# Routing of the last three elements behind expert tiles, gathers four tiles ahead, and two lower weight blocks on GpSimd, in a fused attention and expert kernel

## The chip, the cores and the metric

One core of a Trainium2 chip runs the whole program. The metric is the device time of one execution in microseconds. Three runs of the kernel before took 828.64, 829.43 and 830.14, median 829.43.

## What is computed

The input is x, 16 elements of 256 tokens of 256 features, and a context of the same shape. First a gated cross attention with 16 heads of 16 features, then a gated layer of 8 experts of which each token uses the best two:

```python
x = x + tanh(g_xattn[0]) * xattn(layernorm(x), ctx, ctx, Wq, bq, Wk, bk, Wv, bv)
x = x + tanh(g_ffn[0]) * ffn(layernorm(x), router, gate, up, down)
...
probs = softmax(x @ router)                       # 8 experts
weights, indices = top_k(probs, 2)
norm_weights = softmax(weights)
fuse = silu(x @ gate[e]) * (x @ up[e])            # 256 -> 512 features
out = sum over the two experts of norm_weights * (fuse @ down[e])
```

## The kernel before, in words

**Attention steps.** The first part goes through the 16 elements in a software pipeline. A step (`one(Step(i, c))`, c the element) has 16 places h, one for each head. In a step TensorE, VectorE, ScalarE, GpSimd (POOL) and SyncE (SP) work on several elements at once: `prep` (c + 3) is projected, `nxt` (c + 1) has its maxima found, `step` (c) its heads, `post` (c - 1) is gated, added to x and normed, `late` (c - 2) is turned and multiplied with the router, `route` (c - 3) is routed. So the last step with heads is B - 1 = 15, which routes element 12, and elements 13, 14 and 15 are routed in the steps B, B + 1 and B + 2 (16 to 18).

**Routing** of an element is, on VectorE, the top logit and the differences (place 0), 15 short operations that choose two experts (places 2 to 9), three for the weights (12, 13) and some ten that work out slots in a table (15); on ScalarE an exp at place 1 and one at place 11; on TensorE five short matmuls for the ranks (place 14); on POOL four indirect DMAs that write table entries to DRAM (`expert_rows`, L674).

**Expert tiles.** The table groups token rows by expert. 71 tiles of 128 rows follow, eight to a `turn`. For a tile SP loads the row numbers (`info`, L526), POOL gathers the rows (`gather`, L597) into one of four buffers, `AHEAD` = 3 tiles ahead, TensorE turns them (L1324), ScalarE and VectorE split them into a leading and a lower part (`rows_out`, L734 and L1261), TensorE does twelve gate and up matmuls (L1521), ScalarE silu (L839), VectorE the product (L1270), TensorE turns it (L1540) and does the down matmuls of the tile before (L1531), VectorE weighs (L1277), and POOL adds the result to the output rows with an indirect DMA (`scatter`, L687). In POOL's queue of tile n the gather of tile n + 3 stands ahead of the scatter of tile n.

**The plan.** Which expert and rows a tile has is worked out on VectorE in two parts. `early_plan` makes tiles 0 to 15 from the counts of elements 0 to 11, whose 12 x 512 entries are sure to fill these; it stands in step B - 1 at place 7. The late plan (`late_counts`, `late_experts`, `late_plan`) needs all 16 elements and stands in tiles 5, 6 and 7.

**Weights.** The gate and up weights are split in 16 blocks of 128x1024 into a leading part (ScalarE, L784, at the places of `HI_AT`) and a lower part (`lower_part`, L379, VectorE, at the places of `LO_AT`). TensorE waits for all of them ahead of tile 0. The down weights (`load_down`, L507, four loads of 1 MB) are loaded by SP in step B - 1, behind the write of x1 of element 14, and wanted in tile 1.

**Memory.** Buffers of the expert tiles lie over those of the attention: `rows_hi` over x1 of the even elements, so that ScalarE's first `rows_out` waits for element 14's x1 to be written and its norm to be done (`xn_ready`).

**What is moved in the order before.** In step B - 1 POOL adds x to element 14 (L637), norms it (L619 to L628), and then issues the gathers of tiles 0 to 2 (`early_gathers`) and the table writes of element 12. Step B runs whole ahead of tile 0, with the table writes of element 13 at its end. Steps B + 1 and B + 2 are cut up into tiles 0 to 5, element 14's table writes behind scatter 2 and element 15's behind scatter 5.

## Time and profile before

| | |
|---|---|
| median of three runs | 829.43 us |
| the profiled execution's own time | 836.34 us |
| its span (first to last instruction) | 834.6 us |
| TensorE busy | 734.1 us, 88% of the span |
| VectorE, ScalarE, GpSimd busy | 469.9, 424.3, 380.0 us |
| mean granted TensorE clock | 0.951 of full |
| step B - 1 begins / tile 0's matmuls begin / tile 9's | about 401 / 434.20 / 500.03 us |

The profile is of one execution. Its columns: an operation is named by line, engine, kind, and output<-input; "x4" is a count; what stands after an arrow in brackets is what the engine waited for. A window row gives the stretch, its length, then busy time and count of PE (TensorE matmuls), PEld (weight loads), DVE (VectorE), ACT (ScalarE), POOL (GpSimd), then the granted TensorE clock, the mean share of the 16 DMA engines and GB/s. All times are from the span's start.

### The profile page before, as it was taken

To read this page: it belongs to the slowest core of one execution; us is meant where nothing else is said; L and a number is where in the kernel's file an instruction comes from. 1 tells how busy PE (TensorE), PEld (TensorE's weight loads), DVE (VectorE), ACT (ScalarE), POOL (GpSimd) and SP (SyncE) were. 2 spreads that over 40 slices of the span, in tenths; PEclk is the share of its full clock that TensorE was granted. 3 is DMA by queue.
4 is the path that set the end of the run, shared out by engine and by line. 5 is a ranking of instruction groups with operands and counts; after the bars stand their busy time and mean duration, and the time that the engine had idled before them with its cause. 6 is when DMAs were issued, how large, how long until landed. Compare 5 with 4: busy or idle time off the path is not lost.

```text
span 834.6 us, 17681 instructions
## 1 busy us (share of the span) xinstructions
PE 734.1 (88%) x4806; PEld 552.4 (66%) x4807; DVE 469.9 (56%) x1488; ACT 424.3 (51%) x758; POOL 380.0 (46%) x419
## 2 busy tenths in 40 slices
PE   3379999989898999988759779999999999999996
PEld 2256666556566666644347658888888887888884
DVE  4167889979797999988875442222223232222221
ACT  2228888958687888886835313232323222222221
POOL 4422333545354554434373544444444444444452
PEclk9689999999899999998859889999999999999999
DMA  4477888987778877773193333333333333333232
GB/s 133 134 185 209 233 240 237 140 200 153 174 185 178 175 178 193 188 188 101 39 255 50 29 36 52 51 51 51 50 50 50 50 48 50 48 52 48 45 58 32
DMA packets 84998, 96.41 MB, mean 116 GB/s; under 512 B 21104, under 2 KB 72304, under 8 KB 84944
## 3 DMA queue, kind: packets, MB, share of 16 engines
q1 hardware_dynamic: 68976, 77.06, 38.0%
q0 software_dynamic: 15680, 18.69, 15.0%
q8 instruction: 27, 0.44, 0.3%
q14 instruction: 27, 0.22, 0.2%
q10 hardware_dynamic: 288, 0.00, 0.0%
HBM read 64.83 MB, written 30.88 MB: 115 GB/s over the span
## 4 chain that ended last, share of the span: by engine, by line
PE 61%; issue 9%; ACT 8%; DMA 7%; DVE 6%; POOL 2%; SPq 1%; another core or an unknown queue 0%; POOLq 0%; ACTq 0%; DVEq 0%
PE bank L1521 22%; PE bank L1531 14%; ACT work L769 4%; PE bank L1335 4%; PE bank L1394 4%; PE bank L1342 4%; DMA work<-split_k 4%; PE bank L1540 3%; PE bank L1357 3%; PE bank L1371 3%; DMA rows_in<-normed_rows,row_info 2%; ACT work L791 2%; PE bank L1324 2%; DVE maxes L1071 1%; DMA out_rows<-y_sb,row_info 1%
## 5 line engine op out<-in xcount | busy, mean ns | idle before, releaser
L1071 DVE TENSOR_REDUCE maxes<-bank 128x2 f32<-128x512 f32 x256 | 172.7, 678 | 45.8 <-PE bank L1371 43.5
L687 POOL DMA_INDIRECT out_rows<-y_sb,row_info x71 | 112.5, 1584 | 179.4 <-DVE y_sb L1277 159.0
L791 ACT ACTIVATE work<-bank 128x512 f32<-128x512 f32 x256 | 152.8, 603 | 66.6 <-PE bank L1394 60.8
L1270 DVE TENSOR_TENSOR silu<-silu,bank 128x512 f32<-128x512 f32 x71 | 48.9, 688 | 183.6 <-PE bank L1521 178.4
L1531 PE MATMUL bank<-w_dn,hid_t 128*128 x568 | 137.8, 387 | 0.8 <-ACT hid_t L846 0.8
L1521 PE MATMUL bank<-hi,rows_hi 128*128 x284 | 118.0, 416 | 4.7 <-issue 4.6
L1371 PE MATMUL bank<-work 96*128 96x256 bf16 x512 | 101.2, 280 | 22.1 <-DMA work<-split_k 12.9
L1531 PEld LDWEIGHTS bank<-w_dn,hid_t 128*128 128x128 f32 x568 | 104.8, 195 | 12.7 <-issue 1.0
L1521 PE MATMUL bank<-hi,rows_lo 128*128 x284 | 112.0, 394 | 0.0
L1521 PE MATMUL bank<-w_lo,rows_hi 128*128 x284 | 111.7, 393 | 0.0
L1394 PE MATMUL bank<-work 112*128 112x256 bf16 x512 | 101.0, 280 | 9.4 <-ACT work L791 9.3
L846 ACT COPY hid_t<-bank 128x512 f32<-128x512 f32 x71 | 41.6, 586 | 130.4 <-PE bank L1540 130.4
L614 POOL TENSOR_TENSOR work<-work 128x512 bf16<-128x512 f32 x32 | 37.0, 1156 | 121.2 <-ACT work L754 117.4
L597 POOL DMA_INDIRECT rows_in<-normed_rows,row_info x71 | 71.6, 1009 | 21.6 <-issue 20.4
L1394 PEld LDWEIGHTS bank<-work 112*128 112x128 bf16 x512 | 42.8, 101 | 53.4 <-issue 18.7
L1335 PE MATMUL bank<-work 128*128 128x256 f32 x256 | 75.1, 426 | 1.6 <-ACT work L830 1.6
L1277 DVE TENSOR_SCALAR y_sb<-bank,row_info 128x256 f32<-128x256 f32 x71 | 34.4, 484 | 70.6 <-DMA out_rows<-y_sb,row_info 46.3
L1371 PEld LDWEIGHTS bank<-work 96*128 96x128 bf16 x512 | 46.3, 99 | 41.9 <-DVE maxes L1071 17.1
L839 ACT ACTIVATE silu<-bank 128x512 f32<-128x512 f32 x71 | 42.5, 598 | 61.9 <-PE bank L1521 61.0
L674 POOL DMA_INDIRECT expert_rows<-entry,slots x64 | 64.1, 1002 | 19.6 <-issue 19.2
L1357 PE MATMUL bank<-work 128*32 128x256 f32 x1024 | 72.4, 397 | 0.6 <-ACT work L791 0.6
L734 ACT CAST rows_hi<-bank 128x256 fp32r<-128x256 f32 x71 | 26.4, 372 | 81.5 <-PE bank L1324 81.5
(147 smaller groups left out, 1132.3 us busy)
## 6 DMA issues: line engine op xcount, KB each, us to landing
work<-in_x SPq DMA_DIRECT2D x32, 256.0 KB, 6.3
work<-in_ctx_t SPq DMA_DIRECT2D x32, 256.0 KB, 5.0
split_k<-work SPq DMA_DIRECT2D x16, 384.0 KB, 3.5
split_q<-work SPq DMA_DIRECT2D x16, 384.0 KB, 4.5
work<-split_q SPq DMA_DIRECT2D x32, 192.0 KB, 3.6
work<-split_k SPq DMA_DIRECT2D x32, 192.0 KB, 4.1
work<-split_q SPq DMA_DIRECT2D x32, 128.0 KB, 3.6
work<-split_k SPq DMA_DIRECT2D x32, 128.0 KB, 4.0
```

The costliest lines, as they stand in the source:

```text
L597: nc.gpsimd.indirect_dma_start(out=rows_in[k][:, :], out_offset=None, in_=rows_from(normed, number), in_offset=bass.IndirectOffsetOnAxis(a ...
L674: nc.gpsimd.indirect_dma_start(out=table[:, :], out_offset=bass.IndirectOffsetOnAxis(ap=slots[k][:, n:n + 1], axis=0), in_=entry[k][:, n, ...
L687: nc.gpsimd.indirect_dma_start(out=rows_from(out, number), out_offset=bass.IndirectOffsetOnAxis(ap=row_info[w][:, 0:1].bitcast(U32), axis= ...
L791: nc.scalar.activation(probs[h % NPROB], st_bank[h % 2][:, :], ACT.Exp, scale=float(HD) ** -0.5).then_inc(exp_done, 1)
L1071: nc.vector.tensor_reduce(maxes[:, v // 8, (v // 4) % 2, 2 * (v % 4):2 * (v % 4) + 2], s_bank[v % 2][:, :].rearrange("p (h s) -> p h s", h ...
L1270: nc.vector.tensor_tensor(silu[n % 2][:, :], silu[n % 2][:, :], gu_bank[n % 2][1][:, :], ALU.mult).then_inc(hid_ready, 1)
L1335: i = nc.tensor.matmul(to[:, c * S:(c + 1) * S], w_qk[t][:, dt, c, :], of[:, dt, :], start=dt == 0, stop=dt == DT - 1)
L1357: i = nc.tensor.matmul(pv_bank[STRIP * s:STRIP * (s + 1), (g % 2) * S:(g % 2 + 1) * S], v_aug[el.turn()][:, kt, h, :], probs[h % NPROB][:, ...
L1371: i = nc.tensor.matmul(s_bank[v % 2][:, (h - h0) * S:(h - h0 + 1) * S], q_st[k][0:KROWS, h, j * P:(j + 1) * P], k_st[k][0:KROWS, h, :], st ...
L1394: i = nc.tensor.matmul(st_bank[h % 2][:, kt * S:(kt + 1) * S], k_st[k][0:KROWS + MAXROWS, h, kt * P:(kt + 1) * P], q_st[k][0:KROWS + MAXRO ...
L1521: i = nc.tensor.matmul(gu_bank[n % 2][g][:, :], rows[n % 2][:, dt, :], w[:, bass.ds(expert * F, F)], start=dt == 0 and m == 0, stop=dt == ...
L1531: i = nc.tensor.matmul(bank[4][:, 0:D], hid_t[n % 2][:, ft, :], w_dn[:, ft, bass.ds(expert * D, D)], start=ft == 0, stop=ft == FT - 1)
```

## The change

1. `AHEAD` is 4: four early gathers, and in tile n the gather of tile n + 4.
2. `one` gets a parameter `kept`: "route" leaves the routing of a step alone, "rest" all but the routing. In step B - 1 the choices of element 12 stay (VectorE's places 0 to 11, and ScalarE's exp), its weights, slots, ranks and table writes go into tile 0. Step B's heads and norm of element 15 stay ahead of the tiles or beside tile 0, its routing of element 13 goes into tiles 1 to 3. Elements 14 and 15 follow in tiles 3 to 6 and 6 to 9. The table writes of elements 12, 13, 14 and 15 stand behind scatters 0, 3, 6 and 9. The turning of the normed rows of elements 14 and 15 (L1478) goes into tiles 1 and 4, their router matmuls into tiles 2 and 5, and the late plan into tiles 9 to 11.
3. The early plan moves from place 7 to place 1 of step B - 1, and POOL's early gathers to the start of that step.
4. Lower blocks 10 and 11 are made by POOL (`POOL_LO`), between the early gathers and the addition of x to element 14. VectorE has two fewer.
5. Elements 13, 14 and 15 use other PSUM banks for their turned rows and logits (`xn_bank`, `logits_at`). `y_sb` lies over the residual of element 15 and no longer over normed rows, and the wait for `xn_out` in tile 1 goes. ScalarE and VectorE have their second turn written out.

```diff
-        AHEAD = 3
+        AHEAD = 4
...
-        y_sb = [sb(f"y_sb{k}", [P, D]) for k in range(2)]
+        sb("first_normed", [P, QT, D])
         silu = [sb(f"silu{k}", [P, F]) for k in range(2)]
         hid_t = [sb(f"hid_t{k}", [P, FT, P]) for k in range(2)]
-        sb("first_residual", [P, QT, D])
         rows_lo = [sb(f"rows_lo{k}", [P, DT, P], F32R) for k in range(2)]
+        y_sb = [sb(f"y_sb{k}", [P, D]) for k in range(2)]
...
-                 (B - 1, 2): (8,), (B - 1, 4): (9,), (B - 1, 7): (10,), (B - 1, 9): (11,),
+                 (B - 1, 2): (8,), (B - 1, 4): (9,),
                  (B - 1, 13): (12,), (B - 1, 15): (13,), (B, 8): (14,), (B, 9): (15,)}
+        POOL_LO = (10, 11)
...
+                if kept == "route":
+                    step = lead = prep = post = NOWHERE
+                if kept == "rest":
+                    route = NOWHERE
+                if isinstance(step.i, int) and step.c == B - 1:
+                    early_gathers()
+                    for n in POOL_LO:
+                        pool.wait_ge(hi_ready, n + 1)
+                        lower_part(nc.gpsimd, n).then_inc(pool_lo_ready, 1)
...
-                if isinstance(step.i, int) and step.c == B - 1:
-                    early_gathers()
...
             steps(pool, one)
+            one(Step(0, B - 1), "rest")
+            one(Step(0, B), "rest")
...
-                    if first and n == 2:
-                        one(Step(0, B + 1))
-                    if first and n == 5:
-                        one(Step(0, B + 2))
+                    if isinstance(i, int) and U * i + n in (0, 3, 6, 9):
+                        one(Step(0, B - 1 + (U * i + n) // 3), "route")
...
-            one(Step(0, B + 1), (1,))
+            one(Step(0, B - 1), range(11))
+            one(Step(0, B - 1), range(11, H), "rest")
+            one(Step(0, B), (3, 4), "rest")
+            act.wait_ge(x1_out[0], 16 * B // 2)
+            act.wait_ge(xn_ready, QT * (B - 1))
+            rows_out(0, 0)
+            one(Step(0, B - 1), (11,), "route")
+            one(Step(0, B), (1,), "route")
...
-                    if isinstance(step.i, int) and step.c == B - 1 and h == 7:
+                    if isinstance(step.i, int) and step.c == B - 1 and h == 1:
                         early_plan()
...
+                    if isinstance(number, int) and number in (0, 3, 6, 9):
+                        if number == 0:
+                            one(Step(0, B - 1), (12, 13), "route")
+                        one(Step(0, B - 1 + number // 3), (15,), "route")
+                        if 0 < number < 9:
+                            one(Step(0, B + number // 3), (0,), "route")
+                    if isinstance(number, int) and number in (1, 4, 7):
+                        one(Step(0, B + number // 3), range(2, 10), "route")
+                    if isinstance(number, int) and number in (2, 5, 8):
+                        one(Step(0, B + number // 3), (12, 13), "route")
...
             pe.wait_ge(hi_ready, PIECES)
-            pe.wait_ge(lo_ready, PIECES)
+            pe.wait_ge(lo_ready, PIECES - len(POOL_LO))
+            pe.wait_ge(pool_lo_ready, len(POOL_LO))
```

**POOL's queue from the table writes of element 11 on** (`expert_rows` table writes, `rows_in` gathers, `out_rows` scatters, `w_lo` lower blocks; L637 and L660 add x). Before:

```order
L674 DMA expert_rows<-entry,slots 33792x2 x4
L637 TENSOR_TENSOR work<-work 128x256 x2
L619 TENSOR_TENSOR rstd<-mv,minus_half 128x2
L621 TENSOR_TENSOR shift<-mv,rstd 128x2
L628 TENSOR_SCALAR work<-work,rstd,shift 128x256 x2
L597 DMA rows_in<-normed_rows,row_info 128x256 x3
L674 DMA expert_rows<-entry,slots 33792x2 x4
```

Now:

```order
L695 DMA expert_rows<-entry,slots 33792x2 x4
L611 DMA rows_in<-normed_rows,row_info 128x256 x4
L392 TENSOR_TENSOR w_lo<-w_gu,hi 128x1024 x2
L660 TENSOR_TENSOR work<-work 128x256 x2
L642 TENSOR_TENSOR rstd<-mv,minus_half 128x2
L644 TENSOR_TENSOR shift<-mv,rstd 128x2
L651 TENSOR_SCALAR work<-work,rstd,shift 128x256 x2
```

The gathers and two new blocks have moved ahead of element 14's addition and norm, and the table writes of element 12 are gone from here.

**POOL's queue in the tiles.** Before, from scatter 2 on:

```order
L687 DMA out_rows<-y_sb,row_info 3072x256
L674 DMA expert_rows<-entry,slots 33792x2 x4
L597 DMA rows_in<-normed_rows,row_info 128x256
L687 DMA out_rows<-y_sb,row_info 3072x256
L597 DMA rows_in<-normed_rows,row_info 128x256
```

Now, from the gather of tile 4 on:

```order
L611 DMA rows_in<-normed_rows,row_info 128x256
L710 DMA out_rows<-y_sb,row_info 3072x256
L695 DMA expert_rows<-entry,slots 33792x2 x4
L611 DMA rows_in<-normed_rows,row_info 128x256
L710 DMA out_rows<-y_sb,row_info 3072x256
```

A set of table writes stands behind scatter 0 and again behind 3, 6 and 9, where there were sets behind 2 and 5; the gather behind scatter n is that of tile n + 5, where it was n + 4.

**VectorE around tile 0's first rows** (`rows_lo` is the lower part of the gathered rows, `den` to `mv` the tail of an element, `lg` its logits). Now:

```order
L928 TENSOR_SCALAR mv<-mv 128x2
L392 TENSOR_TENSOR w_lo<-w_gu,hi 128x1024 x3
L1287 TENSOR_TENSOR rows_lo<-bank,rows_hi 128x256
L953 RECIPROCAL den<-bank 128x16
L963 SCALAR_TENSOR_TENSOR work<-bank,tanh_g,den 128x256
L953 RECIPROCAL den<-bank 128x16
L963 SCALAR_TENSOR_TENSOR work<-bank,tanh_g,den 128x256
L1161 TENSOR_TENSOR work<-work 128x256 x2
```

Before, the tail of element 15 and element 13's slots stood ahead of `rows_lo`:

```order
L379 TENSOR_TENSOR w_lo<-w_gu,hi 128x1024
L922 RECIPROCAL den<-bank 128x16
L932 SCALAR_TENSOR_TENSOR work<-bank,tanh_g,den 128x256
L922 RECIPROCAL den<-bank 128x16
L932 SCALAR_TENSOR_TENSOR work<-bank,tanh_g,den 128x256
L1135 TENSOR_TENSOR work<-work 128x256 x2
```

and after seventeen more rows:

```order
L1055 TENSOR_SCALAR token_f<-token_f 128x2
L1261 TENSOR_TENSOR rows_lo<-bank,rows_hi 128x256
L955 TENSOR_REDUCE top_lg<-bank 128x2
L960 TENSOR_TENSOR lg<-bank,top_lg 128x16
L1270 TENSOR_TENSOR silu<-silu,bank 128x512
```

Now element 15's tail follows `rows_lo` and lies in tile 0, ahead of element 13's logits.

## Rows read from the trace of the kernel before

**Rows 1.** Windows, tile by tile (us; busy, count in brackets; clock, DMA share, GB/s)

```profile
434.20:440.97 6.77, 6.13 (x23) 4.67 (x24) 2.02 (x8) 2.81 (x5) 5.29 (x7) 0.70 0.85 94
440.97:447.15 6.18, 6.18 (x41) 5.38 (x40) 3.50 (x15) 2.43 (x6) 0.59 (x1) 1.00 0.23 42
...
452.28:458.22 5.94, 5.59 (x29) 4.27 (x28) 3.37 (x20) 4.40 (x7) 2.58 (x2) 1.00 0.29 44
...
463.58:476.07 12.49, 7.31 (x32) 5.64 (x29) 2.02 (x7) 4.33 (x6) 5.23 (x5) 0.73 0.44 33
...
486.70:500.03 13.33, 7.28 (x26) 5.60 (x27) 3.77 (x12) 1.52 (x3) 5.82 (x5) 0.74 0.37 31
...
500.03:541.10 41.07, 40.54 (x206) 34.05 (x205) 12.00 (x24) 12.45 (x24) 20.67 (x16) 1.00 0.33 51
```

**Rows 2.** Chain of waits, 418 to 520: start us, us, what

```profile
423.24 6.99 DMA rows_in<-normed_rows,row_info
...
465.81 5.90 DMA rows_in<-normed_rows,row_info
...
489.63 6.10 DMA rows_in<-normed_rows,row_info
...
500.28 2.76 PE bank L1521 x12
```

**Rows 3.** Timeline of POOL: start us, us, operation, idle before it

```profile
415.78 1.42 POOL L637 TENSOR_TENSOR work<-work 128x256 f32<-128x256 f32 x2 [7.92 <-DVE work L932]
...
421.04 2.02 POOL L628 TENSOR_SCALAR work<-work,rstd,shift 128x256 f32<-128x256 f32 x2 [0.30 <-POOL shift L621]
...
482.38 1.59 POOL L687 DMA_INDIRECT out_rows<-y_sb,row_info  x1 [2.27 <-DVE y_sb L1277]
484.28 0.97 POOL L674 DMA_INDIRECT expert_rows<-entry,slots  x1 [0.30 <-issue]
```

**Rows 4.** Timeline of DVE around the hand-over

```profile
406.80 0.17 DVE L1176 TENSOR_SCALAR cum_a<-prefer 128x8 f32<-128x8 f32 x1
...
411.82 0.17 DVE L1214 CAST plan_row<-t_row 128x16 int32<-128x16 f32 x1
...
418.03 1.22 DVE L379 TENSOR_TENSOR w_lo<-w_gu,hi 128x1024 fp32r<-128x1024 f32 x1
...
427.88 0.25 DVE L922 RECIPROCAL den<-bank 128x16 f32<-128x16 f32 x1
...
431.69 0.22 DVE L901 TENSOR_SCALAR mv<-mv 128x2 f32<-128x2 f32 x1
...
439.20 0.69 DVE L1270 TENSOR_TENSOR silu<-silu,bank 128x512 f32<-128x512 f32 x1 [4.41 <-PE bank L1521]
```

**Rows 5.** Timeline of the SP queue: the transfers it issues

```profile
413.01 2.62 SPq L526 DMA_DIRECT2D row_info<-expert_rows  x3
```

**Rows 6.** DMA issues by tile: KB each, median us to landing

```profile
row_info<-expert_rows SPq DMA_DIRECT2D x71, 1.0 KB, 1.7
```

**Rows 7.** Window after the table entries of element 11 were issued

```profile
408.00:411.00 3.00, 1.65 (x14) 1.15 (x12) 2.59 (x16) 2.95 (x5) 0.00 (x0) 1.00 0.01 0
```

**Rows 8.** Groups by line and shape: two-input operations on POOL

```profile
L614 POOL TENSOR_TENSOR work<-work 128x512 bf16<-128x512 f32 x32 | 37.0, 1156 | 121.2 <-ACT work L754 117.4 <-issue 3.8
...
L637 POOL TENSOR_TENSOR work<-work 128x256 f32<-128x256 f32 x30 | 21.8, 729 | 47.8 <-DVE work L932 47.5 <-issue 0.3
```

**Rows 9.** Page, groups of instructions: rounding of gathered rows on ACT

```profile
L734 ACT CAST rows_hi<-bank 128x256 fp32r<-128x256 f32 x71 | 26.4, 372 | 81.5 <-PE bank L1324 81.5
```

**Rows 10.** Timeline of ACT in tile 0

```profile
435.05 1.28 ACT L839 ACT_TABLE_LOAD   x1
437.16 0.60 ACT L839 ACTIVATE silu<-bank 128x512 f32<-128x512 f32 x1 [0.82 <-PE bank L1521]
```

**Rows 11.** Line L507 (down weights), time from issue to landing

```profile
L507 SPq DMA_DIRECT2D w_dn<-in_w_down x4: 389/1129/3140, 418.3 to 422.0; - x4
...
DMA to landing us min/median/max: 6.9/10.6/17.6
```

More of the change, by code:

```diff
@@ L339, in steps @@
                     one(Step(i, FIRST + c))
-            for c in range(LAST + 1, B + 1):
+            for c in range(LAST + 1, B - 1):
                 one(Step(0, c))
@@ L536, in _ @@
             steps(sp, one)
-            one(Step(0, B + 1))
+            for c in range(B - 1, B + 2):
+                one(Step(0, c))
             for n in range(NW, EARLY_TILES):
@@ L735, in rows_out, with one @@
                                ).then_inc(rows_hi_sb, 1)
-            def one(step, places=range(H)):
+            def one(step, places=range(H), kept="all"):
                 nxt, prep, lead, post, late, route = (step.to(1), step.to(3), step.to(4), step.to(-1), step.to(-2),
                                                       step.to(-3))
+                if kept == "route":
+                    step = nxt = prep = lead = post = late = NOWHERE
+                if kept == "rest":
+                    route = NOWHERE
                 def first_part(j):
@@ L901, in norm_stats, with one @@
                 nc.vector.tensor_scalar(mv_of[:, :, 1], mv_of[:, :, 1], EPS, None, ALU.add).then_inc(done, 1)
-            def one(step, places=range(H)):
+            def one(step, places=range(H), kept="all"):
                 nxt, prep, lead, post, late, route = (step.to(1), step.to(3), step.to(4), step.to(-1), step.to(-2),
                                                       step.to(-3))
+                if kept == "route":
+                    step = nxt = prep = lead = post = late = NOWHERE
+                if kept == "rest":
+                    route = NOWHERE
                 def project_rest(j):
@@ L1305, in turn @@
                         late_experts()
-                    if first and n == 7:
+                    if isinstance(number, int) and number == 11:
                         late_plan()
+            one(Step(0, B - 1), range(12))
+            one(Step(0, B - 1), range(12, H), "rest")
+            one(Step(0, B), (8, 9), "rest")
             rows_out(0, 0)
-            one(Step(0, B + 1), (0,))
+            one(Step(0, B), (10, 11, 13, 14), "rest")
+            one(Step(0, B), (0,), "route")
             turn(0, True, False)
-            with dve.Fori(1, TURNS - 1) as i:
+            turn(1, False, False)
@@ L1313, in _ @@
+            with dve.Fori(2, TURNS - 1) as i:
                 turn(i, False, False)
@@ L1326, in rows_in_t, with one @@
                 i.then_inc(rows_ps, 1)
-            def one(step, places=range(H)):
+            def one(step, places=range(H), kept="all"):
                 nxt, prep, lead, post, late, route = (step.to(1), step.to(3), step.to(4), step.to(-1), step.to(-2),
                                                       step.to(-3))
+                if kept == "route":
+                    step = nxt = prep = lead = post = late = NOWHERE
+                if kept == "rest":
+                    route = NOWHERE
                 def project_heads(t, c, of, to):
@@ L1454, in one @@
                         maxima_t(nxt, 0)
-                    if isinstance(step.i, int) and step.c == B and h == 10:
-                        rows_in_t(0, 0, 16)
                     if lead.live() and h == 13:
@@ L1499, in one @@
                         pe.wait_ge(r_w_in, 16)
[L1500 removed]
+                        to = logits_at(late)
                         for j in range(QT):
```

103 lines of the change are left out of this document (48 added, 55 removed).

## The prediction

> **What bounds the kernel now.** I read the windows cut at the tile starts first. From the tenth tile on the kernel is steady: eight tiles take 41.07 us, 5.13 each, and TensorE works in 40.54 of them [rows 1]. Nothing in the change touches that stretch, so the gain or loss lies before 500. There the first nine tiles (0 to 8, from 434.20 to 500.03) are uneven: tiles 5 and 8 take 12.49 and 13.33, with a granted clock of 0.73 and 0.74 (part of each at 1.2 instead of 2.4 GHz), where all steady ones have 1.00. From the start of tile 1 to the start of tile 9 59.06 us pass where eight steady tiles would take 41.07: 18.0 us of excess.
>
> The chain of waits says what the two long tiles wait for: gathers of rows, issued at 465.81 and 489.63, that land 5.90 and 6.10 later; a third stands ahead of tile 0, issued at 423.24 and landed after 6.99 [rows 2]. POOL's timeline says why they were issued late: scatter 5 at 482.38, then the four table writes of element 15 from 484.28, and only then the gather [rows 2, 3]. The gather ahead of tile 0 stands behind the norm of element 14, which ends at 421.04 + 2.02 = 423.06 [rows 3].
>
> **The hand-over, step by step.** The change puts four gathers and two lower weight blocks in POOL's queue ahead of the addition of x for element 14. When can the gathers start? On VectorE the early plan runs from 406.80 to 411.82 + 0.17, so 5.2 us [rows 4]; it now starts ahead of element 12's choices and two lower blocks, some 4.7 us earlier, and ends about 407.3. SP issued the first row info at 413.01, 1.0 after the plan [rows 5], and such a transfer lands 1.7 later [rows 6]. But SP also waits for the table entries of element 11. The DMA engines' share is 0.01 from 408 to 411 [rows 7], so these have landed by then; I take 410.5. That gives: info issued at 411.3, landed at 413.0, and four gathers at 1.3 each (four table writes fill 484.28 to 489.63 [rows 2, 3]) until 418.2.
>
> Then the two lower blocks, 128x1024 f32 each. No such operation stands in the trace on POOL. The nearest rows are 729 ns for 128x256 and 1156 ns for 128x512 [rows 8]: a straight line gives 2.0 us for 1024, four times the shorter 2.9. I take 2.2, nearer to the first because the longer shape is the nearer one; both: 4.4, until 422.6. The Trainium skill (GPSIMD Engine Reference, section 3.1 on elementwise cycle accounting) speaks against the move: a two-input operation on 2048 f32 takes 4497 ns there, 1.96 times VectorE's, so an estimate of 2.25 us a block; by it the sum would be 0.1 later. No row here shows the operation itself. On VectorE a block takes 1.13 to 1.22 [rows 4], and the two taken off it save 2.3; they are no gain, since the addition that stood at 415.78 behind VectorE's heads of element 14 could start at 413.5 now and waits in POOL's queue instead. It takes 1.42 [rows 3] and, after a gap of 0.1, ends at 424.1; before, it ended at 417.20.
>
> From that addition the path is as before: statistics, one lower block, POOL's norm, 417.20 to 423.06, so 5.9 [rows 3]. The three later lower blocks of VectorE (3.4) run beside the norm. ScalarE may write the rounded rows only after the norm (they lie over x1), 0.37 [rows 9], VectorE the rest of them, about the same. Tile 0 starts at 424.1 + 5.9 + 0.9 = 430.9, against 434.20: 3.3 earlier. The gathers have landed long before, and TensorE had its part of element 15's heads done by 423.24, when the chain turned to the gather [rows 2].
>
> Tile 0 itself gets longer. Behind its rounding VectorE now has the whole tail of element 15, in the trace 427.88 to 431.69 + 0.22, 3.7 without the three routing operations in between [rows 4], then the logits of element 13 (0.4). ScalarE waits for those with an exp, loads the silu table, 1.28, and runs silu, 0.60 [rows 10]. So silu ends at tile start + 6.4 and, with the product (0.69) and 1.1 from its end to the next tile's start (439.20 + 0.69 to 440.97), tile 0 takes 8.1 where it took 6.77 [rows 1, 4]. Tile 1 starts at 439.0: 2.0 earlier.
>
> **The down weights.** SP issues their four loads behind the write of x1 of element 14, which waits for the addition. Before, the first load stood at 418.3, 1.1 after the addition, the last at 422.0, landing 17.6 later at 439.6 [rows 11]: 21.3 from first issue to last landing. Now the first is issued at 425.2. With the same 21.3 they land at 446.5; tile 1 wants them behind its twelve first matmuls (2.76) and two transposes [rows 2], 3.0 after its start, so at 442.0, and would wait 4.5. The low end is the median landing of 10.6 for the last one, 439.5 and no wait. The gathers and eight table writes that shared the engines then are gone, so I take the middle, 2.2.
>
> **The tiles after.** What routing costs between tiles I read from rows without a gather wait: tile 1, with logits and ranks, 6.18, so 1.05; tile 3, with the exp and its two table loads, 5.94, so 0.8 [rows 1]. Tiles 5 and 8 account for 15.6 of the 18.0; what is left, 0.6, lies in tiles 2, 4, 6 and 7 and goes with the late plan, which only moves (to tiles 10 to 12). The change has two of the first kind (2.1), two of the second (1.6), that 0.6, and one set of ranks alone and two sets of transposes, no more than tile 1's excess together (1.1): 5.4.
>
> The gather waits: the gather issued at 489.63 landed at 495.73, 9.0 after tile 8 began at 486.70, and was wanted 3.0 after: a wait of 6.0. Four ahead, a set stands one tile earlier against the tile that wants its rows: the same wait less 5.13, so 0.9, and up to 0.3 more where tile 7 was itself lengthened. So each of the four sets (behind tiles 0, 3, 6, 9) leaves 1.2 less what routing adds to the two tiles between: 0.2 twice, where logits and ranks stand there, then 1.1 and 0.9, together 2.4. POOL has room: a gather, 1.3, and a scatter, 1.9, per tile and 5.4 for a set [rows 2, 3] make 15.0 in three tiles of 15.4. Excess after: 5.4 + 2.4 = 7.8 for 18.0: gain 10.2. Three edits I cost at nothing: the turn written out instead of looped (steady tiles keep TensorE busy to 98.7%), the other banks for normed rows (they take a wait for VectorE out of the last step, where TensorE is ahead anyway), and the products' buffers laid elsewhere, over the residual of element 15, which is added before.
>
> **Sum**: 2.0 - 2.2 + 10.2 = 10.0 us less. The profiled execution took 836.34 (span 834.6), which would become 826.3; it is 6.9 above the median of 829.43, and I assume the waits are as long in the unprofiled ones: **819.4 us**.
>
> **Rivals.**
> - **The down weights decide** (0.2). They land after the full 21.3, tile 1 waits 4.5, and the clock falls as it did in tile 5, whose excess of 7.4 is 2.3 more than its wait (471.71, landed, less 466.58, wanted): 819.4 + 2.3 + 2.3 = 824.0. For it: the same requests in the same queue. Against: less traffic beside them.
> - **No new waits** (0.22). Weights in time and the gathers land in 4 instead of 6: 819.4 - 2.2 - 2.4 = 814.8.
> - **POOL's queue decides, slower** (0.08). Place: the gather behind each set of table writes. Instead of two sets the tiles now carry four. The waits may total 2.4 + 10.0 = 12.4 before nothing is gained, 3.1 a set with the clock's share. Were they 6.2 with 2.3 of clock each, as now, they made 34 instead of 2.4: 851. That needs a landing of 11 instead of 6 after issue; the longest seen is 6.99, under full DMA load [rows 2].
> - **It doesn't do what it says** (0.04). The hand-over does not move since the lower blocks take 2.9 and the info comes at 413 as before, 3.0 later in all, the weights follow, and each gather wait is 1.8 longer: 10.0 - 3.0 - 7.2 leaves 829.2, no change.
>
> The forecast has 0.46. I take a range of 812.5 to 826: below, no waits and a start 2.1 earlier still (info at once, blocks at 2.0); above, the weights' rival with the clock low in one gather wait too. A measurement of this kernel tells 0.2% (1.7 us) from no change. Faster 0.88, same 0.04, slower 0.08.
>
> **What would show it.** Tile 0 starts some 3 us earlier after a gap in TensorE from about 421, with POOL's two blocks in it. Tiles 5 and 8 are at 5 to 6.5 at full clock. The down matmuls of tile 0 stand behind 0 to 4.5 us of idle. The forecast is wrong if a tile behind table writes again takes over 8 us, if the lower blocks take over 3 us, or if tile 1 starts after 441.

## The result, and the profile after

The changed kernel took **827.47 us** in the median of 20 runs (821.08 to 835.25), the kernel before 830.72 (826.06 to 834.59) on the same chip: ratio **0.9935**, 95% interval 0.9912 to 0.9958. That is 3.25 us less by the medians, where 10.0 were forecast; the median lies above the range's upper end of 826. The ratio leaves out four of the 20 runs of the changed kernel (833.65 to 835.25), which count as slow; the two medians over all runs stand at 0.9961. Measured twice more, the ratio was 0.9996 (0.9967 to 1.0025) and 0.9958 (0.9925 to 0.9991), so the gain is between none and 0.9%.

The profiled execution took 822.6 us with a span of 820.8, where the span before was 834.6. Most of these 13.8 us are not the change's: the row at which ScalarE begins element 15's exps stands at 400.30 before and at 390.93 after, 9.4 earlier, and nothing that was changed lies ahead of it. In the eleven further profiles of the experiments, alike up to there, it stands between 398.2 and 407.4. The attention part itself takes a different time from one execution to the next. Its granted clock is a part of that: from 60 us to that exp it was 0.98 in this profile and 0.94 in that of e5, the latest at 407.4, but 0.97 both in that of before and in that of e4 (399.3), so it doesn't account for all. Everything below is therefore counted from that exp on: 434.3 us before, 429.9 after.

Windows of the changed kernel, tile by tile, from the first gate matmul of tile 0 (423.02); columns as in [rows 1]:

```profile
423.02:431.13 8.11, 5.79 (x19) 4.36 (x19) 5.33 (x24) 2.91 (x5) 2.00 (x4) 0.71 1.10 345
431.13:438.05 6.92, 6.92 (x30) 5.80 (x31) 2.35 (x12) 1.16 (x4) 1.05 (x1) 0.79 0.16 54
438.05:444.21 6.16, 6.16 (x42) 5.35 (x41) 4.03 (x18) 2.61 (x6) 4.49 (x4) 1.00 0.22 24
...
466.73:473.36 6.63, 5.58 (x29) 4.26 (x28) 3.95 (x23) 4.81 (x7) 4.28 (x4) 1.00 0.40 60
...
484.54:491.43 6.89, 5.41 (x27) 4.30 (x27) 3.44 (x22) 1.32 (x3) 1.99 (x3) 1.00 0.52 49
...
501.68:511.59 9.91, 6.58 (x30) 5.17 (x28) 1.91 (x4) 1.56 (x3) 5.97 (x6) 0.88 0.41 41
511.59:552.70 41.11, 40.58 (x202) 33.96 (x201) 11.32 (x24) 12.46 (x24) 21.34 (x17) 0.99 0.35 53
```

The 12 to 13 us tiles of [rows 1] are gone. In their place many tiles take 6.1 to 6.9, from the third on at full clock, and one, tile 13, takes 9.91, with a clock of 0.88. The gather of tile 14's rows that it waits for is the first piece of the chain of waits between 408 and 515; the timeline of TensorE shows the same wait from the other side:

```profile
502.72 5.23 DMA rows_in<-normed_rows,row_info
```

```profile
507.99 0.44 PE L1351 MATMUL bank<-ident,rows_in 128*128 128x128 f32 x2 [3.33 <-DMA rows_in<-normed_rows,row_info]
```

It answers to the gathers of 465.81 and 489.63 in [rows 2]: still a gather issued right behind four table writes, now the set behind scatter 9. The prediction had named a tile of over 8 us behind table writes as a sign that it is wrong.

The hand-over, in POOL's timeline, against [rows 3]:

```profile
404.45 0.99 POOL L611 DMA_INDIRECT rows_in<-normed_rows,row_info  x1 [6.75 <-DMA row_info<-expert_rows]
...
409.23 4.68 POOL L392 TENSOR_TENSOR w_lo<-w_gu,hi 128x1024 fp32r<-128x1024 f32 x2
413.85 1.41 POOL L660 TENSOR_TENSOR work<-work 128x256 f32<-128x256 f32 x2
417.68 1.63 POOL L642 TENSOR_TENSOR rstd<-mv,minus_half 128x2 f32<-128x2 f32 x1 [2.42 <-DVE mv L928]
419.39 0.52 POOL L644 TENSOR_TENSOR shift<-mv,rstd 128x2 f32<-128x2 f32 x1
420.22 1.75 POOL L651 TENSOR_SCALAR work<-work,rstd,shift 128x256 f32<-128x256 f32 x2 [0.30 <-POOL shift L644]
```

and TensorE, which stands idle for 9.27 us ahead of its first gate matmul. The granted clock is 0.50 in the whole stretch from 411 to 423.02, so it had fallen before this gap began (at 413.75):

```profile
423.02 0.79 PE L1554 MATMUL bank<-hi,rows_hi 128*128 x1 [9.27 <-DVE rows_lo L1287]
```

The down weights, against [rows 11]: issued from 415.8 to 418.4, all landed 12.0 us after the last issue, 430.4; tile 1, which wants them, begins at 431.13.

```profile
DMA to landing us min/median/max: 5.6/9.2/12.0
```

### The profile page after: what moved, and what is told of

Its sections match the earlier page's. It is cut to its first block and busy times, and to the rows that moved or that the text cites. A ratio compares the mean times of both kernels' runs of the same rounds, so it can differ in the third digit from the quotient of the medians.

```text
span 820.8 us, 17657 instructions
## 1 busy us (share of the span) xinstructions
PE 729.5 (89%) x4806; PEld 548.9 (67%) x4807; DVE 467.2 (57%) x1486; ACT 429.4 (52%) x762; POOL 385.6 (47%) x421
## 5 line engine op out<-in xcount | busy, mean ns | idle before, releaser
L1564 PE MATMUL bank<-w_dn,hid_t 128*128 x568 | 135.3, 381 | 0.8 <-ACT hid_t L867 0.8
L1564 PEld LDWEIGHTS bank<-w_dn,hid_t 128*128 128x128 f32 x568 | 102.8, 191 | 12.2 <-issue 1.0
L1425 PE MATMUL bank<-work 112*128 112x256 bf16 x512 | 101.3, 281 | 10.7 <-ACT work L816 10.2
L637 POOL TENSOR_TENSOR work<-work 128x512 bf16<-128x512 f32 x32 | 37.0, 1158 | 113.4 <-ACT work L779 109.4
L1366 PE MATMUL bank<-work 128*128 128x256 f32 x256 | 72.7, 414 | 1.6 <-ACT work L851 1.6
L1554 PEld LDWEIGHTS bank<-hi,rows_hi 128*128 128x128 f32 x284 | 54.5, 192 | 27.0 <-issue 17.7
```

What stands on the lines that cost most here:

```text
L1366: i = nc.tensor.matmul(to[:, c * S:(c + 1) * S], w_qk[t][:, dt, c, :], of[:, dt, :], start=dt == 0, stop=dt == DT - 1)
L1425: i = nc.tensor.matmul(st_bank[h % 2][:, kt * S:(kt + 1) * S], k_st[k][0:KROWS + MAXROWS, h, kt * P:(kt + 1) * P], q_st[k][0:KROWS + MAXRO ...
L1554: i = nc.tensor.matmul(gu_bank[n % 2][g][:, :], rows[n % 2][:, dt, :], w[:, bass.ds(expert * F, F)], start=dt == 0 and m == 0, stop=dt == ...
L1564: i = nc.tensor.matmul(bank[4][:, 0:D], hid_t[n % 2][:, ft, :], w_dn[:, ft, bass.ds(expert * D, D)], start=ft == 0, stop=ft == FT - 1)
```

## The experiments

Eleven runs follow, two of them of the changed kernel as it is. Each trace is cut at the exp that begins element 15 (E), the first gate matmul of tile 0, the product of tile 0 (silu times up, on VectorE), the product of tile 14 and the end. "Excess" is the time from the product of tile 0 to that of tile 14 less fourteen steady tiles of 5.13 [rows 1]. All in us, from one profile each; the ratio is to the kernel before on the same chip, over 5 to 16 runs of each kernel. What is said below to last "from product to product" goes by the tile whose product begins it.

| kernel | E to tile 0 | to its product | excess | E to end | ratio (95%) |
|---|---|---|---|---|---|
| before | 33.9 | 5.0 | 17.7 | 434.3 | 1 |
| changed | 32.1 | 6.1 | 14.2 | 429.9 | 0.9935 (0.9912 to 0.9958) |
| changed, second | 32.8 | 6.1 | 16.4 | 432.4 | 0.9996 (0.9967 to 1.0025) |
| changed, third | 32.6 | 6.1 | 17.6 | 433.4 | 0.9958 (0.9925 to 0.9991) |
| e1 lower blocks back | 28.2 | 6.1 | 21.1 | 432.4 | 0.9942 (0.9907 to 0.9976) |
| e2 gather ahead of the writes | 32.2 | 6.1 | 18.2 | 436.0 | 1.0002 (0.9970 to 1.0034) |
| e3 before, four ahead | 33.4 | 5.3 | 8.7 | 424.8 | 0.9896 (0.9860 to 0.9931) |
| e4 changed, three ahead | 31.0 | 6.1 | 36.2 | 450.8 | 1.0195 (1.0139 to 1.0250) |
| e5 changed, writes spread | 32.4 | 6.1 | 6.9 | 423.6 | 0.9841 (0.9794 to 0.9889) |
| e6 = e5 and e1 | 28.1 | 6.1 | 6.9 | 419.3 | 0.9799 (0.9748 to 0.9850) |
| e7 = e3, writes spread | 33.5 | 5.4 | 2.8 | 419.3 | 0.9808 (0.9762 to 0.9854) |
| e8 = e6, addition on VectorE | 25.5 | 6.1 | 6.9 | 416.7 | 0.9787 (0.9739 to 0.9835) |
| e9 = e6, blocks behind the norm | 29.7 | 5.4 | 5.8 | 419.4 | one run, 825.76 us |

### The changed kernel again (twice)

No edit.

> The changed kernel as it is, a second time, beside the next three on one chip. If most of the 13.8 us between the two profiled executions were luck of the clock before the last step (9.4 of them had passed when element 15's exps began), this profile again shows the regions of the change alike: about 32 us from the first exp of element 15 to the first gate matmul of tile 0, and 14 us of excess over steady tiles in the tiles 1 to 14, while the time up to element 15 differs by several us from run to run. Ratio to the kernel before 0.991 to 0.996. Rival: the 9.4 us belong to the change in some way not seen; then the time up to element 15 is again near 391 and not near 400.

Element 15's first exp stood at 402.1 and 401.0: the 390.9 of the first profile was the chance of one execution, and the rival falls. The hand-over came out alike three times (32.1, 32.8, 32.6). The tiles did not: which gather waits pull the clock down with them differs, so the excess went from 14.2 to 16.4 and 17.6, where 14 was expected. The second ratio lies above the forecast band of 0.991 to 0.996. The third measurement was expected so:

> The changed kernel once more, for the size of the result: the first measurement gave 0.9935 (0.9912 to 0.9958), the second 0.9996 (0.9967 to 1.0025). Theory (the change gains 0.8 to 2 us ahead of tile 0, and gains or loses with how many of its gather waits turn into a stretch at the lower clock: excess of 14 to 16 us where before has 17.8): between 0.991 and 0.999. Rival (one of the two was a chip's own): outside of that.

Its ratio is 0.9958, inside; its excess of 17.6 is above the 14 to 16 expected. The chips or the occasions differ by some tenths of a per cent; what can be said is 0.9935 to 0.9996, a gain of at most 1%.

The second profile shows best what ends a tile's wait. Its chain of waits behind the set of tile 9:

```profile
497.58 1.62 DMA out_rows<-y_sb,row_info
...
499.51 1.00 POOL rows_in L611
500.52 4.95 issue
...
505.67 3.82 DMA out_rows<-y_sb,row_info
...
510.28 4.63 DMA out_rows<-y_sb,row_info
...
514.94 0.59 POOL expert_rows L695
...
517.23 6.39 DMA rows_in<-normed_rows,row_info
```

Scatter 7 is issued at 497.58, behind a set of writes and a gather, and scatter 8 not before 505.67, since a scatter waits until the one before it has landed. That wait is in the kernel's own text, before and after (`scatter`, L708 of the changed kernel):

```python
pool.wait_ge(y_out, 16 * number)
```

Scatter 8 takes 3.82 to land, and scatter 9 goes out at 510.28. Behind its issue POOL goes on to the four writes of the last set (the chain also counts scatter 9's landing, which they don't wait for), and only then comes the gather that tile 13 wants. POOL is done issuing scatter 9 at 511.87 and starts the writes 0.30 later, so their entries were ready: from 497.58 to 517.23 the chain runs through POOL's queue and its **scatters**, not through routing.

### e1: the two lower blocks back on VectorE

```diff
-                 (B - 1, 2): (8,), (B - 1, 4): (9,),
+                 (B - 1, 2): (8,), (B - 1, 4): (9,), (B - 1, 7): (10,), (B - 1, 9): (11,),
-        POOL_LO = (10, 11)
+        POOL_LO = ()
```

> The two lower weight blocks back on VectorE behind the heads 7 and 9, all else as changed. Theory (POOL's queue sets the start of tile 0: 4.7 us of blocks stand ahead of the addition of x, and the norm behind it runs slower beside VectorE's blocks): the addition starts 3 to 4.6 us earlier, tile 0 starts some 28 us after the first exp of element 15 instead of 32.1, TensorE's gap ahead of it shrinks from 9.3 to about 5 us, and the kernel gains 3 to 4 us on the changed one. Rival (another engine's end of element 15 sets the start, or VectorE's blocks cost there what they save on POOL): tile 0 starts 31 to 33 us after that exp, and the time is the changed one's within 0.2%.

The theory holds: the addition of x follows the last gather at once, tile 0 starts 28.2 after the exp instead of 32.1 to 32.8, and TensorE's gap is 4.80 instead of 9.27.

```profile
417.35 0.94 POOL L611 DMA_INDIRECT rows_in<-normed_rows,row_info  x1 [0.30 <-issue]
418.31 1.43 POOL L660 TENSOR_TENSOR work<-work 128x256 f32<-128x256 f32 x2
```

```profile
427.49 0.79 PE L1554 MATMUL bank<-hi,rows_hi 128*128 x1 [4.80 <-DVE rows_lo L1287]
```

In the medians it is 3.6 us under the changed kernel measured beside it (833.66 against 837.27), though its ratio of 0.9942 is no better than the changed kernel's first. In the profile the hand-over's gain is lost again in the tiles: the excess is 21.1 where the changed kernel's is 14.2 to 17.6, with TensorE waits of 1.8, 3.9 and 4.2 us for gathers. Where the tiles have no such waits the same edit is seen alone (e6 against e5 below): 4.3 us, from the exp to tile 0 and to the end alike. VectorE had room for both blocks: putting them on GpSimd lost some 4 us.

### e2: the gather ahead of the table writes

```diff
                     scatter(n % 2, n % NW, U * i + n)
                     if isinstance(i, int) and U * i + n in (0, 3, 6, 9):
+                        ahead(n + 1 + AHEAD)
                         one(Step(0, B - 1 + (U * i + n) // 3), "route")
```

(and no gather a turn later, ahead of scatters 1, 4, 7 and 10).

> The gather of the next tile stands ahead of each set of four table writes on POOL instead of behind it (its rows buffer is free by then), all else as changed. Theory (the rows of tiles 11 and 14 come late because their gathers stand behind the table writes): the waits of 1.5 us in tile 10 and 3.3 us in tile 13 go, and the lowered clock behind the second with them; excess of tiles 1 to 14 falls from 14.2 to 8 to 9.5 us, the time by 4 to 6 us against the changed kernel. Rival (the gathers land late because the queue's own transfers are slow, wherever they stand): waits of over 1 us stay at those tiles or move to the next gather, and the time is the same within 0.2%.

The theory fails, the rival holds: same time as the changed kernel, excess 18.2. The gathers put first were in time; two of those after them, of tiles 12 and 15, were not, and TensorE waits 5.03 and 3.06 for them. The scatters had fallen back: scatters 8 and 11 go out 13.1 and 11.3 behind their rows. The chain of waits, near tile 14:

```profile
518.05 1.60 POOL out_rows L710
519.65 0.30 issue
519.96 6.30 DMA rows_in<-normed_rows,row_info
```

So it isn't the place of one gather behind four writes that costs. The forecast and my reading of the first profile had both taken it for that.

### e3 and e4: four ahead without the moved routing, the moved routing without four ahead

```diff
-        AHEAD = 3
+        AHEAD = 4
```

in the kernel before (e3); the reverse in the changed one (e4).

> The kernel before with the rows gathered four tiles ahead and nothing else. Theory (a tile more of lead hides most of a wait of 6 us behind a set of table writes): tiles 5 and 8 go from 12 to 13 us to about 7, excess of the tiles falls from 17.8 to 7 to 9 us, and the kernel is 8 to 10 us (1.0 to 1.2%) faster than before, so faster than the changed one, whose two more sets of writes among the tiles cost more than their way out of the hand-over gives. Rival (without the moved routing POOL's backlog eats the lead: the fourth gather ahead has to stand ahead of element 14's writes): one of the two waits stays at 3 us or more with its clock, and the gain is under 5 us.

> The changed kernel with the rows gathered three tiles ahead, as before. It fills the square: before with 3 and 4 ahead, changed with 3 and 4 ahead. What is taken from the four runs so far: a scatter waits in POOL's queue until the scatter before it has landed (3.85 us after its issue, 4.65 from one to the next), and the one issued behind a set of four table writes and a gather lands 6 to 9 later, so three tiles with a set need some 20 us of POOL where they last 15.4 to 17; the scatters fall behind, and the gathers queued behind them with them. Theory (backlog): with one tile less of lead all four sets stop TensorE, 4 us or more each with the clock's share; excess of the tiles 1 to 14 goes from 14 to 21 us to over 30, the kernel is 10 us or more slower than the changed one. Rival (each set's wait stands alone and four ahead was hiding only 5.1 of two of them): excess up by 5 to 9 us, no more.

e3 took 828.90 where before took 837.26: 8.4 less, as the theory said, by one constant, and 8.4 less than the changed kernel measured beside it (837.27). Tiles 5 and 8 now take 4.8 and 5.0 from product to product, but one long tile is left behind the second set, 10.99 us with a TensorE wait of 3.95, which is what the rival had said of the waits:

```profile
486.49 6.24 DMA rows_in<-normed_rows,row_info
```

e4 is 2% slower than before, with one such wait behind each set (tiles 3, 6, 9 and 12 count 14.1, 12.3, 11.8 and 13.6 us from product to product), as the backlog theory had it; the rival's 5 to 9 us more of excess are far from the 36.2 measured. Its chain goes through gathers and through scatters by turns:

```profile
452.53 6.68 DMA rows_in<-normed_rows,row_info
...
464.73 3.80 DMA out_rows<-y_sb,row_info
...
477.52 5.24 DMA rows_in<-normed_rows,row_info
...
488.27 3.86 DMA out_rows<-y_sb,row_info
...
494.10 5.99 DMA out_rows<-y_sb,row_info
```

The four corners, by ratio to the kernel before on each chip: before 1 and 0.9896, changed 1.0195 and 0.9935 to 0.9996 (three, then four ahead). The lead is worth 1.0% in the old placement and 2.0 to 2.6% in the new one; the rest of the edit (two more sets among the tiles, and the two blocks on POOL) costs 2.0% at three ahead and 0.4 to 1.0% at four. The change bundled a large gain with a loss that took most or all of it.

### e5: the same writes, spread

```diff
-                    if isinstance(i, int) and U * i + n in (0, 3, 6, 9):
-                        one(Step(0, B - 1 + (U * i + n) // 3), "route")
+                    if isinstance(i, int) and U * i + n in WRITES_AT:
+                        el, ns = WRITES_AT[U * i + n]
+                        table_writes(Step(0, el), ns)
```

with 0: 2 writes, 1: 1, 2: 1, and so on for each set, 9: 2, 10: 2.

> The changed kernel with the same sixteen table writes spread over the tiles: two behind the tile at which a set stood, one behind each of the next two (the last set two and two), instead of four at once. POOL's count of instructions is the same. Theory (backlog by the scatters' landings: a write fits in the 1.7 us in which POOL waits for a landing, four in a row do not, and they delay the landing of the scatter behind them): the scatters keep within some 3 us of their rows, no gather is late, excess of the tiles 1 to 14 falls from 14.2 (16.4 in the second profile) to 7.5 to 9.5, the time by 6 to 8 us against the changed kernel. Rival (POOL or the queue is simply full, 15 us of instructions in 15.4): the waits of over 1 us stay, only at other tiles, and the excess stays over 13.

Measured: excess **6.9**, no tile over 6.4 us from product to product, no gather late, ratio 0.9841. The excess is under the 7.5 to 9.5 that was expected, and the gain on the changed kernel, 8 to 13 us by the ratios, over the 6 to 8. It is the decisive run: the count of instructions on POOL is the same, and the rival of a queue that is simply full falls, since TensorE has no wait of over 0.6 us for a gather in the tiles 0 to 14. In each tile POOL issues one or two writes in the time in which it would otherwise wait for a landing. Its timeline behind two writes, with scatters 4 and 5:

```profile
477.10 0.99 POOL L615 DMA_INDIRECT rows_in<-normed_rows,row_info  x1 [0.30 <-issue]
481.37 1.61 POOL L718 DMA_INDIRECT out_rows<-y_sb,row_info  x1 [3.29 <-DMA out_rows<-y_sb,row_info]
483.29 0.97 POOL L634 DMA_INDIRECT expert_rows<-entry,slots  x1 [0.31 <-issue]
484.57 0.99 POOL L615 DMA_INDIRECT rows_in<-normed_rows,row_info  x1 [0.30 <-issue]
485.96 1.63 POOL L718 DMA_INDIRECT out_rows<-y_sb,row_info  x1 [0.41 <-issue]
```

The changed kernel's timeline, with scatters 6 to 9:

```profile
475.34 1.60 POOL L710 DMA_INDIRECT out_rows<-y_sb,row_info  x1 [1.74 <-issue]
...
483.61 1.62 POOL L710 DMA_INDIRECT out_rows<-y_sb,row_info  x1 [0.30 <-issue]
485.53 1.00 POOL L611 DMA_INDIRECT rows_in<-normed_rows,row_info  x1 [0.30 <-issue]
491.14 1.60 POOL L710 DMA_INDIRECT out_rows<-y_sb,row_info  x1 [4.60 <-issue]
493.04 1.19 POOL L611 DMA_INDIRECT rows_in<-normed_rows,row_info  x1 [0.30 <-issue]
495.74 1.59 POOL L710 DMA_INDIRECT out_rows<-y_sb,row_info  x1 [1.51 <-issue]
497.63 0.98 POOL L695 DMA_INDIRECT expert_rows<-entry,slots  x1 [0.30 <-issue]
```

There scatter 7 goes out behind four writes and a gather, 8.27 after scatter 6, where two scatters with only a gather between them stand 4.6 apart. The other three sets hold the next scatter up alike (8.34, 8.28 and 8.27), since four writes of 1.27 and a gather of 1.3 come to more than a landing. Scatter 7 then lands at 490.35 by its semaphore in the trace, 6.7 us later, where a scatter with only a gather ahead of it takes 3.85. Scatter 8 has had its rows since 483.80 + 0.47 = 484.27:

```profile
483.80 0.47 DVE L1303 TENSOR_SCALAR y_sb<-bank,row_info 128x256 f32<-128x256 f32 x1
```

and is issued 6.9 us after them, with POOL idle for 4.60. In the trace the lag of a scatter behind its rows goes 0.9, 3.6, 3.5, 2.7 (tiles 0 to 3), 5.1, 3.7, 2.9 (4 to 6), 4.7, 6.9, 4.0, 7.1, 7.6 (7 to 11). Each set adds to it and two tiles don't take it off. In e5 it stays at or under 4.1 in all of the tiles 0 to 11, where some 3 were expected. The 3.29 of idle time ahead of scatter 4 in e5's timeline is the landing of scatter 3, 7.9 us after its issue with one write and a gather ahead of it: spreading the writes took away the 8.3, not every long landing.

### e6 and e7: what adds

e6 is e5 with e1's edit; e7 is e3 with its two sets spread over the tiles 2 to 4 and 5 to 7 in the same manner.

> The writes spread as in the run before, and the two lower blocks back on VectorE. Theory: the two gains add, since one lies ahead of tile 0 (3.9 us at its start in the run with the blocks back) and the other in tiles 1 to 14: 10 to 12 us under the changed kernel, ratio to the kernel before 0.984 to 0.989. Rival (what the hand-over gives is taken back later, as in the run with the blocks back, whose tiles had 21.1 us of excess): ratio 0.990 or above.

> The kernel before, four tiles ahead, with its two sets of table writes spread in the same way (two, one, one behind the tiles 2 to 4 and 5 to 7). Theory (backlog): the one long tile left with four ahead (10.99 us between the products of tiles 9 and 10) goes; excess from 8.7 to 2.5 to 4 us, ratio to the kernel before 0.981 to 0.985 where four ahead alone has 0.990. Rival: that tile waits for its gather for another reason (rows info, the late plan), and stays.

Both theories hold. The two gains of e6 lie in different stretches and add (28.1 as in e1, 6.9 as in e5): 819.72 us where before took 838.11, 18.4 less. Its ratio of 0.9799 is better than the 0.984 to 0.989 expected. In e7 the last long tile goes (excess 2.8), 16.6 less. The two reach the same 419.3 from the exp to the end, one by an earlier tile 0, one by fewer sets among the tiles: the routing of elements 12 and 13 that the change put among the tiles costs there (6.9 less 2.8, and 6.1 less 5.4 in tile 0) about what e6 gains in the hand-over (33.5 less 28.1). A window over 75 us of e7's tiles shows how little is left there: TensorE busy for 73.70 at full clock.

```profile
440.00:515.00 75.00, 73.70 (x380) 61.14 (x379) 35.27 (x130) 30.37 (x52) 44.00 (x37) 1.00 0.41 46
```

### e8: the addition of x on VectorE too

```diff
-                    if not last_element(post):
+                    if not vector_adds(post):
                         add_x(0)
                         add_x(1)
...
-                    if post.live() and h == 11 and last_element(post):
+                    if post.live() and h == 11 and vector_adds(post):
```

where vector_adds is true of elements 14 and 15.

> The last but one kernel (writes spread, lower blocks on VectorE) with the addition of x for element 14 on VectorE as well, right behind its gated heads, as it already is for element 15. There VectorE is done with the heads at 417.7 and idle until 422.3, while POOL's addition stands behind four gathers until 420.9 and ends at 422.3. Theory (POOL's queue of gathers holds the addition, the addition holds the norm, the norm holds tile 0): the addition ends some 3.5 us earlier, the norm is then held by the gathers' end alone, tile 0 starts 2 to 4 us earlier (24 to 26 us after the first exp of element 15 instead of 28.1), ratio to the kernel before 0.974 to 0.978. Rival (the lower blocks 14 and 15, whose upper parts ScalarE writes only at 422 to 424, set the start then): no earlier than 27, ratio 0.979 to 0.981.

Tile 0 starts 25.5 after the exp, 2.6 earlier than in e6, inside the band; the region from the exp to the end is the shortest of all, 416.7. The ratio, 0.9787 (0.9739 to 0.9835), does not tell it from e6's, and lies above the 0.974 to 0.978 expected. The kernel takes 2.1% less than before, and 14.2 us (1.7%) less than the changed kernel measured beside it (821.04 against 835.27). Now the norm is held by the gathers, the last of which ends at 422.20, and then by VectorE's blocks, beside which its last step takes 3.11 instead of 1.75:

```profile
422.21 1.31 POOL L660 TENSOR_TENSOR rstd<-mv,minus_half 128x2 f32<-128x2 f32 x1
423.61 0.20 POOL L662 TENSOR_TENSOR shift<-mv,rstd 128x2 f32<-128x2 f32 x1
424.11 3.11 POOL L669 TENSOR_SCALAR work<-work,rstd,shift 128x256 f32<-128x256 f32 x2 [0.31 <-POOL shift L662]
```

### e9: the norm with nothing beside it

```diff
                         dve.wait_ge(hi_ready, n + 1)
+                        if n >= 13:
+                            dve.wait_ge(xn_ready, QT * (B - 1))
                         lower_part(nc.vector, n).then_inc(lo_ready, 1)
```

> A measurement of the norm of element 14 on POOL by itself: the same kernel as e6 (writes spread, lower blocks on VectorE), with VectorE's three lower blocks 13 to 15 held until the norm is written, so that nothing runs on VectorE beside it. In all profiles so far with these blocks beside it, POOL's three steps took 1.63, 0.52 and 1.75 us; the norm of element 15, beside small operations, took 0.70, 0.20 and 1.10. Theory (the three blocks, which read two inputs from SBUF, slow POOL): the steps take 0.7, 0.2 and 1.1, 1.9 us less; tile 0 itself starts 1 to 2.5 us later than in e6, since the blocks now follow the norm. Rival (the first norm step is slow for its data or its place): they take 1.6, 0.5 and 1.7 as before.

The norm's three steps on POOL with VectorE held back:

```profile
427.22 0.73 POOL L657 TENSOR_TENSOR rstd<-mv,minus_half 128x2 f32<-128x2 f32 x1 [2.42 <-DVE mv L937]
428.03 0.20 POOL L659 TENSOR_TENSOR shift<-mv,rstd 128x2 f32<-128x2 f32 x1
428.53 1.09 POOL L666 TENSOR_SCALAR work<-work,rstd,shift 128x256 f32<-128x256 f32 x2 [0.30 <-POOL shift L659]
```

and in e6, with the three blocks beside it:

```profile
424.71 1.63 POOL L657 TENSOR_TENSOR rstd<-mv,minus_half 128x2 f32<-128x2 f32 x1 [2.42 <-DVE mv L937]
426.42 0.52 POOL L659 TENSOR_TENSOR shift<-mv,rstd 128x2 f32<-128x2 f32 x1
427.25 1.75 POOL L666 TENSOR_SCALAR work<-work,rstd,shift 128x256 f32<-128x256 f32 x2 [0.30 <-POOL shift L659]
```

```profile
424.54 3.49 DVE L396 TENSOR_TENSOR w_lo<-w_gu,hi 128x1024 fp32r<-128x1024 f32 x3
```

From the first step's start to the last one's end: 2.40 us alone, 4.29 beside the blocks, which keep their own pace (3.49 for three; 3.50 in e9). The theory holds: the steps alone take the 0.7, 0.2 and 1.1 that it gave. As a whole e9 starts tile 0 1.6 later than e6, since the blocks follow the norm.

## Why the prediction was wrong

The direction was right in two of the three measurements, the size in none: 3.25 us instead of 10.0, 827.5 outside 812.5 to 826. Up to the start of tile 1 and its down weights the forecast was right by luck: it had 2.0 less 2.2, and tile 1 began 40.2, 41.0 and 41.0 us after the exp where before had 40.7, with no wait for weights, so two errors of some 2 us cancelled. The miss lies in the tiles after: 10.2 us were forecast there, 4.2, 1.7 and 0.8 were gained. Step by step:

- **The plan and the gathers ahead of the norm**: right. The forecast counted 12.7 to 17.9 us after element 15's first exp for the four gathers (413.0 to 418.2, exp at 400.30); they ran at 13.5 to 18.3.
- **Lower blocks on POOL**: 2.34 each instead of 2.2, 0.3 in all. The Trainium skill's figure (GPSIMD Engine Reference, section 3.1), an estimate of 2.25 a block, was nearer than my 2.2. What the step missed was the alternative: I priced the blocks at "no gain" on VectorE, and did not ask what they cost at the head of POOL's queue. e1: 4 us.
- **"From that addition the path is as before", 5.9**: it was 6.7 (415.26 to 421.97). Before, only the norm's last step was slowed (2.02 instead of 1.09, [rows 3]); now all three stood beside VectorE's blocks, which the prediction let "run beside the norm" at no price. e9 prices them at 1.9 us. With the 0.8 more on this path, 0.4 from the gathers, 0.3 from the blocks and 0.1 from the rounding, tile 0 gained 1.8 us instead of 3.3, and 1.1 and 1.3 in the other two profiles.
- **Tile 0 takes 8.1**: it took 8.11.
- **The down weights, 2.2**: no wait in any profile. They landed 14.6 after the first issue, not 21.3. That rival is out, and the term was 2.2 too dear; it hid a part of the other errors.
- **What routing costs in the tiles, 5.4**: e5, which has the same routing and no late gather, has 6.9 from product to product, 1.5 more.
- **The gather waits, 2.4 for four sets, and "POOL has room"**: the step that failed. The prediction added up instructions: gathers, scatters and a set make 15.0 us in three tiles of 15.4. It left out that POOL's scatter waits for the landing of the one before (3.85 after its issue, up to 8.3 behind four writes), so that the queue's instructions are not all it needs time for. From scatter 0 to scatter 9 POOL took 438.81 to 495.74, 19.0 for three tiles, while their rows came every 17.9 (437.94 to 491.76). The waits that this leaves came to 1.48 and 3.33 us with a stretch at lower clock in the first profile; in the third, tiles 10 and 13 took 10.9 and 10.8 from product to product, 11.5 over steady ones together. On the forecast's own basis, from the start of tile 1 (431.13) to that of tile 14 (511.59) less thirteen steady tiles, the best of the three profiles has 13.8 of excess where 7.8 was forecast; the others have 16.3 and 17.3. Less the 6.9 of e5, the waits with their clock came to 6.9, 9.4 and 10.4 us where 2.4 was forecast.
- **The rival "POOL's queue decides"** named the place and got the mechanism half right: the queue was the limit, but its turning point was put at a landing of 11 us for the gather, when the late gathers landed 5.2 to 7.3 after their issue, where before had 5.9 and 6.1. What grew was the time until they were issued. It had 0.08.
- **The last rival's 829.2** is a slip of the sum: 10.0 - 3.0 - 7.2 is -0.2, so 829.6. Nothing rests on it.

The mistake in one line: the queue was costed by its instructions, and not by the time from one scatter to the next. The 2.27 us of idle time ahead of scatter 5 in [rows 3] looked like room, but scatter 4 had landed only at 481.05 by its semaphore, 0.5 ahead of the rows that this wait ended on (481.55). The trace of before also has the backlog of a set: scatters 3 and 6 go out 3.4 and 4.2 behind their rows and land after 6.4 and 5.7, and the gather of 489.63 stands 5.3 behind the first write. The prediction read these rows only for the instruction times.

## What to carry to other kernels

A queue that waits in order for the landing of its own last transfer has a period set by that landing, not by the sum of its instructions. Extra transfers fit in that wait one or two at a time, as in e5, and are dear in a row, since they hold up the next transfer (8.3 us after the one before instead of 4.6) and with it all that stands behind it. Before costing work moved onto a queue, take its period from start to start in the steady part and its lag behind what feeds it, and follow the lag over several turns. And test the parts of a change alone: here one constant gave 1%, and the rest of the edit took most or all of it back.

## What was not expected of the hardware

- POOL's norm takes 2.40 us alone and 4.29 beside VectorE's subtractions of two SBUF inputs, while these keep their 1.22 us each. The page SBUF — State Buffer of the Trainium skill (section "SBUF: two separate sides") says that such an operation and a GpSimd one that reads SBUF exclude each other for the whole instruction; for POOL the trace agrees: its steps last 0.9, 0.3 and 0.7 us longer, about the 1.0, 0.5 and 0.8 that were left of the block then running. For VectorE it doesn't show it: the next block begins while POOL's step still runs and is no longer than the others. The one block beside the norm that was slowed stands in e8, 1.38 instead of 1.22.
- A scatter of 128 rows lands 3.85 us after its issue with only a gather ahead of it on the queue. With four table writes and a gather ahead it took 5.2, 3.9, 6.7 and 4.9 in the changed kernel's first profile and up to 7.3 and 8.3 in the other two, but also 7.9 once in e5 with one write and a gather ahead. What lengthens a landing is not isolated by these runs.
- Between executions the time up to element 15, alike in all these kernels, varies from 390.9 to 407.4 us, and from 390.9 to 402.1 for the changed kernel alone. Of two single profiles more than half of the difference can lie where nothing was changed: compare stretches, not spans.

What stays open is why the first and second ratios of the changed kernel differ by more than their intervals, and what makes a scatter's landing long.
